# A state-space loop on four engines: which pairs VectorE multiplies directly, and one scaled piece on GpSimd

### Which function is being tuned?

```python
xn = x * jax.lax.rsqrt(jnp.mean(x * x, axis=-1, keepdims=True) + 1e-06) * norm_w
mask = jax.nn.sigmoid((xn @ select_proj_w.T + select_proj_b) * select_gate)
xn = xn * mask
xp = xn @ x_proj_w.T
delta, B_ssm, C_ssm = xp[..., :R], xp[..., R:R + N], xp[..., R + N:]
delta = jax.nn.softplus(delta @ dt_proj_w.T + dt_proj_b)
A = -jnp.exp(A_log)                                     # D x N, D = 256, N = 128
def step(h, inp):
    dt, bt, ct, xt = inp
    h = jnp.exp(dt[:, :, None] * A) * h + (dt * xt)[:, :, None] * bt[:, None, :]
    y = jnp.einsum('bdn,bn->bd', h, ct)
    return (h, y)
# scanned over 256 time steps
return (y + x * D_param) @ out_proj_w.T
```

### What does the change do?

Of the pairs from 4 on, every fourth is direct, where it was every third. Of each four pairs one is direct, two are turned with three of their pieces made by ScalarE and the last one (second state, second half of u) by GpSimd, and one is turned with all four pieces from ScalarE. GpSimd makes its piece right after its product of the pair that lies four earlier, into one of four buffers. The transposes and the scans stay as they are.

```diff
-    by_turning = lambda k: k >= 4 and k % 3 != 0
+    by_turning = lambda k: k >= 4 and k % 4 != 0
+    shared_scale = lambda k: by_turning(k) and k % 4 != 3
+    shared_turns = lambda k: sum(shared_scale(j) for j in range(k + 1))
+    AHEAD = 4
...
-        scaled_u = sb("scaled_u", [P, 2, 2, CT, D])
+        scaled_u, last_scaled_u = sb("scaled_u", [P, 2, 2, CT, D]), sb("last_scaled_u", [P, AHEAD, D])
...
+                if shared_scale(k):
+                    pe.wait_ge(last_scaled, shared_turns(k))
                 for i in range(2):
                     for kc in range(KC):
                         for half in range(CT):
-                            last = nc.tensor.transpose(dbu[k % SLOTS][:, i, kc, half * P:(half + 1) * P],
-                                                       scaled_u[:, turns(k) % 2, i, half, kc * P:(kc + 1) * P], sh.ident[:, :])
+                            if shared_scale(k) and i == 1 and half == 1:
+                                source = last_scaled_u[:, shared_turns(k) % AHEAD, kc * P:(kc + 1) * P]
+                            else:
+                                source = scaled_u[:, turns(k) % 2, i, half, kc * P:(kc + 1) * P]
+                            last = nc.tensor.transpose(dbu[k % SLOTS][:, i, kc, half * P:(half + 1) * P], source, sh.ident[:, :])
...
                 for i in range(2):
                     for half in range(CT):
+                        if shared_scale(k) and i == 1 and half == 1:
+                            continue
                         last = nc.scalar.activation(scaled_u[:, turns(k) % 2, i, half, :], uT[:, half, :], ACT.Copy,
...
+            def scale_last(k):
+
+                if shared_turns(k) == 1:
+                    pool.wait_ge(uT_ready, 1)
+                    pool.wait_ge(bT_ready, 1)
+                if shared_turns(k) > AHEAD:
+                    earlier = [j for j in range(k) if shared_scale(j)][-AHEAD]
+                    pool.wait_ge(dbu_turned, turns(earlier))
+                nc.gpsimd.tensor_scalar(last_scaled_u[:, shared_turns(k) % AHEAD, :], uT[:, 1, :],
+                                        bT[:, 1, 2 * k + 1:2 * k + 2], 1.0, ALU.mult, ALU.mult).then_inc(last_scaled, 1)
...
                                         ALU.mult).then_inc(hc_ready, 1)
+                if k + AHEAD < PAIRS and shared_scale(k + AHEAD):
+                    scale_last(k + AHEAD)
```

More of the change, by code:

```diff
@@ L1916, in ssm_block @@
     bT_done, bT_ready, uT_done, uT_ready = s("bT_done"), s("bT_ready"), s("uT_done"), s("uT_ready")
-    scaled, dbu_turned = s("scaled"), s("dbu_turned")
+    scaled, last_scaled, dbu_turned = s("scaled"), s("last_scaled"), s("dbu_turned")
     dbu_ready, state_ready, hc_ready, last_hc, added = (
```

### What did one profiled run look like?

How to read it: one execution, slowest core, us unless ns; L and a number is a source line. 1 busy time by engine, 2 the same in 40 slices (tenths; PEclk the granted TensorE clock), 3 DMA queues, 4 the chain that set the end, 5 groups by cost and what they waited for, 6 DMA issues and landing times.

```text
span 724.8 us, 13046 instructions; the slowest of 8 cores (707.7 to 724.8 us)
## 1 busy us (share of the span) xinstructions
PE 681.6 (94%) x4475; PEld 589.6 (81%) x4475; DVE 491.3 (68%) x1009; ACT 465.1 (64%) x1136; POOL 439.8 (61%) x337
## 2 busy tenths in 40 slices
PE   7999999998999999989999999999699999999998
PEld 5888879996578999689999986976588788787787
DVE  4787664555515444456777784556999999999544
ACT  5555366651226565456666645547999999999263
POOL 4444166643207555387887845821689899899483
PEclk9999999998888888878999999999899999999999
DMA  8462046664005548102223501812354553432050
GB/s 256 147 183 77 2 113 175 192 218 153 19 1 137 167 155 242 40 0 75 74 78 106 185 4 48 229 37 66 102 134 124 153 137 103 103 100 74 15 160 15
DMA packets 31026, 79.70 MB, mean 110 GB/s; under 512 B 4481, under 2 KB 5761, under 8 KB 30610
## 3 DMA queue, kind: packets, MB, share of 16 engines
q1 hardware_dynamic: 30818, 78.75, 37.8%
q10 hardware_dynamic: 144, 0.13, 0.1%
HBM read 78.47 MB, written 0.39 MB: 109 GB/s over the span
## 4 chain that ended last, share of the span: by engine, by line
PE 52%; ACT 29%; DVE 9%; POOL 5%; issue 3%; DMA 1%; SPq 0%; DVEq 0%; POOLq 0%; ACTq 0%
ACT ss_decay L2162 13%; ACT ss_scaled_u L2178 9%; PE f_gu L222 5%; PE f_gu L223 5%; PE f_gu L224 5%; POOL f_w_l L229 3%; PE a_qk_bank L222 2%; PE f_out L222 2%; PE f_out L224 2%; PE f_out L223 2%; PE a_qk_bank L224 2%; PE a_qk_bank L223 2%; ACT a_exps L497 2%; POOL a_probs L538 2%; PE a_w_o_banks L1508 1%
## 5 line engine op out<-in xcount | busy, mean ns | idle before, releaser
L2211 POOL TENSOR_TENSOR ss_hc<-ss_state,ss_crow 128x1024 f32<-128x1024 f32 x63 | 147.8, 2376 | 41.9 <-DVE ss_state L2287 41.9
L229 POOL TENSOR_TENSOR f_w_l<-ffn_inputs,f_w_h 128x768 fp32r<-128x768 f32 x84 | 137.3, 1651 | 48.0 <-ACT f_w_h L785 48.0
L2287 DVE TENSOR_TENSOR_SCAN ss_state<-ss_decay,ss_dbu 128x1024 f32<-128x1024 f32 x64 | 141.8, 2268 | 0.1
L2072 PE MATMUL ss_y<-ss_hc,ident 128*128 128x256 f32 x512 | 120.1, 385 | 4.5 <-DVE ss_rest L2235 3.8
L2072 PEld LDWEIGHTS ss_y<-ss_hc,ident 128*128 128x128 f32 x512 | 95.2, 192 | 16.7 <-issue 4.1
L2162 ACT ACTIVATE ss_decay<-ss_dt,ss_a_neg 128x256 f32<-128x256 f32 x256 | 106.3, 493 | 0.2
L222 PE MATMUL f_gu<-f_x_h,f_w_h 128*128 128x256 f32 x336 | 99.7, 297 | 2.7 <-POOL f_w_l L229 1.9
L223 PE MATMUL f_gu<-f_x_l,f_w_h 128*128 128x256 f32 x336 | 97.4, 290 | 0.0
L224 PE MATMUL f_gu<-f_x_h,f_w_l 128*128 128x256 f32 x336 | 97.2, 289 | 0.0
L222 PEld LDWEIGHTS f_gu<-f_x_h,f_w_h 128*128 128x128 f32 x336 | 67.4, 200 | 5.2 <-POOL f_w_l L229 5.1
L785 ACT ACTIVATE f_w_h<-ffn_inputs 128x768 fp32r<-128x768 f32 x84 | 70.1, 844 | 1.7 <-PE f_out L224 0.8
(11 more groups left out here) (382 smaller groups left out, 1659.0 us busy)
## 6 DMA issues: line engine op xcount, KB each, us to landing
ffn_inputs<-in_f_w SPq DMA_DIRECT2D x84, 384.0 KB, 4.1
ss_crow<-ss_c_rows SPq DMA_DIRECT2D x64, 256.0 KB, 3.6
attn_inputs<-in_a_w SPq DMA_DIRECT2D x16, 640.0 KB, 4.2
attn_inputs<-in_a_w SPq DMA_DIRECT2D x15, 512.0 KB, 5.8
ffn_inputs<-in_f_hot SPq DMA_DIRECT2D x2, 704.0 KB, 10.4
attn_inputs<-in_rt_wqkvg SPq DMA_DIRECT2D x1, 1024.0 KB
attn_inputs<-in_rt_decay SPq DMA_DIRECT2D x1, 1024.0 KB, 11.8
attn_inputs<-in_rt_w_gate SPq DMA_DIRECT2D x1, 768.0 KB, 12.5
```

The source lines that it names most:

```text
L229: return nc.gpsimd.tensor_tensor(low, value, high.bitcast(F32), ALU.subtract)
L2072: last = nc.tensor.matmul(y[:, m, :], sh.ident[:, :], hc[:, k % DEEP, i, m, :], start=k == 0 and i == 0 and m == 0, stop=k == PAIRS - 1 an ...
L2211: nc.gpsimd.tensor_tensor(hc[:, i, 0:n, :, :], state[:, i, 0:n, :, :], crow[:, k % CROWS, 0:n, :].rearrange("p (i a) t -> p i a t", a=1).b ...
L2287: nc.vector.tensor_tensor_scan(state[:, i, :, :, :].rearrange("p i k t -> p (i k t)"), decay[:, i, :, :, :].rearrange("p i k t -> p (i k t)"),
```

### What were the times without the change?

| What | us |
|---|---|
| Time, median of three runs | 726.87 |
| Profiled execution, its own time | 726.68 |
| Its span, slowest core (core 0) | 724.8 |
| Spans of all cores | 707.7 to 724.8 |
| First to last scan of the loop, starts | 501.8 to 672.3 |
| ScalarE's share of the chain that ended last, whole span | 29% |

### What did the forecast say?

The prediction took ScalarE to bound the loop before and after the change: ten fewer pieces at 0.396 us give 726.9 - 4.0 = 722.9 us, range 720.8 to 726.0 us.

### Faster or slower?

Change in run time: -0.62%.

The changed kernel takes 722.1 us (median of 4 runs, 721.98 to 722.52), beside 726.87 us for the kernel before on the same chip (median of the three runs from 726.49 to 727.48; a fourth took 743.52 and is left out); the ratio is 0.9938, interval 0.9926 to 0.995, which is 3.6 to 5.4 us less. The profiled execution took 722.04 us, its span is 720.2 us (core 5).

What follows compares the result with a forecast made beforehand.

Steps and rivals of the forecast that it cites:

- ScalarE sets the pace: Loop over the 64 pairs: ScalarE, busy 40.00 of 40 us, is the limit; VectorE at 39.83 is nearly as full.
- ScalarE as the limit after the change: Loop after the change: VectorE loses 6.2 us, more than ScalarE, so ScalarE stays the limit at 10.3 us per four pairs.
- The price of a piece: ScalarE in the loop: one instruction costs 0.396 us of its time, since rows of 492 ns overlap.
- The sum: Whole path: ten fewer ScalarE pieces at 0.396 us give -4.0 us, from 726.9 to 722.9 us.
- VectorE's lag at the end of the loop: End of the loop: if this lag goes too, the gain is a little more than 4.0 us.
- GpSimd and TensorE fit: Loop: GpSimd needs 10.3 us per four pairs, level with ScalarE at worst; TensorE gets about 3.3 us more, fitting narrowly.
- The pieces made four pairs ahead: Turned pairs in the loop: GpSimd's pieces are made four pairs ahead, so turns should not wait; no size given.
- the forecast's fear of GpSimd as the limit: Loop: at 0.746 us a piece, GpSimd takes 10.85 us per four pairs instead of 10.55, making about 731 us.

### Why was the prediction right in its number, and where it was not?

The forecast was 722.9 us in a range of 720.8 to 726.0, the time is 722.1. The main cause: two engines, ScalarE and VectorE, were both full in the loop over the pairs, and the change relieves both at once, ScalarE of ten pieces (4.0 us) and VectorE of five products (6.2 us). The loop from first to last scan went from 170.5 to 165.7 us. Each relief by itself is worth nothing clear in the time: with ten pieces moved to GpSimd and the direct pairs as before the loop took 170.5 us, and with fewer direct pairs and ScalarE's work as before 169.6, where the medians of the cores' spans were 710.8 and 710.1 us beside 710.0. So the number held because the change also takes 6.2 us from VectorE, which the forecast used only to argue that ScalarE stays last; without that half its sum of 4.0 us would have met no gain.

**"ScalarE sets the pace" was the step that failed.** The forecast saw that ScalarE was busy for 40.00 of 40 us and VectorE for 39.83, took the first for the limit and the second for merely near. With ten pieces taken from ScalarE alone the time did not change (ratio 1.0004); ScalarE ran 5.8 us ahead of the last scan instead of 1.8, and VectorE went on at 39.83. The forecast worked out ScalarE's round of four pairs before the change, 10.6 us, and not VectorE's. The scans of the kernel before, 520 to 670 us (count, busy us, mean ns, idle before them):

```profile
L2287 DVE TENSOR_TENSOR_SCAN ss_state<-ss_decay,ss_dbu 128x1024 f32<-128x1024 f32 x57 | 126.1, 2268 | 0.0
```

They never waited. Four scans of 126.1/57 = 2.21 us and four thirds of a product of 1.23 are 10.5 us, as long as ScalarE's round to 0.1 us. The busy time from the start of the first scan to the end of the last:

```profile
core 0: us, PE busy (x) PEld busy (x) DVE busy (x) ACT busy (x) POOL busy (x), PEclk, DMA share, GB/s
501.80:674.60 172.80, 158.44 (x881) 134.02 (x879) 171.34 (x91) 169.07 (x420) 147.67 (x63) 0.98 0.43 114
```

VectorE had 172.80 - 171.34 = 1.5 us free in the whole loop. That was all that ScalarE's relief could bring, and the forecast needed 4 us. The chain that ended last did not show this: with two engines full it followed ScalarE, which held 81% of it from 495 to 690 us, and VectorE's scans and products 4%.

**ScalarE as the limit after the change was right.** VectorE loses more than ScalarE, so ScalarE was to stay last, at 10.3 us for four pairs. The rounds measured are 10.39 us on ScalarE, 10.23 on GpSimd and 10.05 on VectorE, and VectorE now waits for decays, 1.4 us from 520 to 666 us. Up to the 30 pieces of the change each piece taken from ScalarE still shortened the loop by its price (0.41 us for the first 20, 0.39 for the last ten).

**The price of a piece was right**: 0.396 us of ScalarE's time though each lasts 492 ns. With 0, 20 and 30 pieces on GpSimd the loop took 177.7, 169.6 and 165.7 us, 0.41 and 0.39 us a piece. The Trainium skill, on the page "ScalarE: Activation LUTs", section "What ACT_TABLE_LOAD costs", says that an instruction's fixed part is 186 ns, a pointer operand adds some 93 ns, and neighbours overlap by 93 ns; with its 0.833 ns per column that is 492 ns for one and 399 in a row, an estimate from the page. This trace agrees, with 492 ns for one and 396 in a row.

**The sum was somewhat small.** The forecast had 4.0 us, and named VectorE's lag at the end of the loop as a little more. In the trace ScalarE's last decay starts 3.6 us sooner, and the last scan follows it by 0.5 us instead of 1.8, which is 1.3 us. Together this is the 4.8 us of the loop (4.9 by these rounded times). On the seven other cores of the kernel before the last scan followed by 1.4 to 1.5 us, and there the lag gave about 0.9.

**GpSimd and TensorE fit, with nothing to spare.** The forecast had both fit narrowly, GpSimd with 10.3 us for four pairs. The piece took 474 ns, the 472 that the same operation showed elsewhere, and not the 746 of the two-input one, so GpSimd did not become the limit. But it is busy for 40.00 of 40 us, and TensorE too. The forecast's working left TensorE 10 - 4 - 3.3 = 2.7 us in the loop; from 520 to 666 us it had 1.7. With a piece in all 45 turned pairs instead of 30, GpSimd was the limit and the loop was back at 170.8 us, though ScalarE had 15 pieces fewer. So the forecast's fear of GpSimd as the limit was a real one; it comes true one piece per four pairs further on.

**The pieces made four pairs ahead** held up no turn in the trace. How much of that lead is needed was not tried.

### What carries over to other kernels?

Where two engines are both above 99% in a stretch, as here, neither of them alone is the bottleneck, and the chain that ended last can name just one of them: compute what a round costs on every engine, before and after the change, and forecast the difference of the largest. A change that relieves one of the two buys only the other's idle time (here 0.17 us in 40, 1.5 in the whole loop), and the rest turns into a longer lead in the buffers. Work moved to an engine with idle time was free here until that engine's round became the longest: two small pieces in four pairs cost nothing, and the third cost all of the gain.

### What did the runs show of the hardware?

VectorE's last two products of the loop read two tensors from SBUF, and where GpSimd's last product still ran the first of them was held up: it took 680 to 690 ns where GpSimd had ended, 973 in the changed kernel, and 2604 with a piece in all 45 turned pairs, where GpSimd was furthest behind; in the last two it ended half a microsecond after GpSimd's. The changed kernel's scans, which read one input from SBUF and one from PSUM, kept their 2262 ns beside a GpSimd that was busy for 40.00 of 40 us. The Trainium skill, on the page "SBUF — State Buffer", section "Who interferes with whom", says that a VectorE instruction with two SBUF inputs contends with a GpSimd instruction that reads SBUF, and that one with at most one, outside VectorE's two-port modes, does not. The runs agree with both, by the 2604 and the 2262 ns.

The changed kernel's loop took 165.7 us on a core whose mean granted clock over the whole span was 0.951 and on one at 0.993. Inside the loop both were at 1.00 but for its start (0.91 from 500 to 520 us on the first, 0.86 from 488 to 500 on the second); the slower core had lost its time before it, and began the loop at 501.7 us instead of 488.0. A lower clock inside the loop goes with a longer loop: with ten pieces moved alone, two cores at 0.91 from 600 to 640 us and 0.81 after it took 173.5 and 173.7 us, the other six 170.5 to 171.0.
